# The GpSimd engine takes over the row numbers, scores and last keys, and the first batch's order changes

**Profile.** How to read it: one execution, slowest core, us unless ns; L and a number is a source line. 1 busy time by engine, 2 the same in 40 slices (tenths; PEclk the granted TensorE clock), 3 DMA queues, 4 the chain that set the end, 5 groups by cost and what they waited for, 6 DMA issues and landing times.

```text
span 236.1 us, 4922 instructions
## 1 busy us (share of the span) xinstructions
PE 213.6 (90%) x1415; PEld 182.2 (77%) x1417; DVE 149.1 (63%) x380; ACT 130.9 (55%) x329; POOL 132.7 (56%) x174
## 2 busy tenths in 40 slices
PE   4999999999996899999989999899889888599995
PEld 4879888897884798798759778677768676498794
DVE  3989689788664479879665578654456644304612
ACT  2477868776554556757873543443324542555741
POOL 3475947900888888887003456544456444546810
PEclk9999999999998899999999999999999999999999
DMA  6999999990361117216412232222231210009931
GB/s 145 335 384 260 221 213 194 160 331 11 70 177 45 45 48 189 69 48 160 99 45 56 77 80 55 79 67 66 74 88 49 68 55 9 0 4 280 297 93 44
DMA packets 30022, 28.28 MB, mean 120 GB/s; under 512 B 2580, under 2 KB 27163, under 8 KB 29361
## 3 DMA queue, kind: packets, MB, share of 16 engines
q1 hardware_dynamic: 27472, 23.77, 40.7%
q0 software_dynamic: 2528, 4.24, 5.7%
HBM read 14.28 MB, written 10.50 MB: 105 GB/s over the span
## 4 chain that ended last, share of the span: by engine, by line
PE 80%; issue 7%; DVE 4%; DMA 3%; ACT 3%; another core or an unknown queue 1%; POOL 1%; SPq 0%; ACTq 0%
PE acc L1251 11%; PE acc L1333 10%; PE big L1071 9%; PE big L1072 7%; PE big L1073 7%; PE mid L1232 6%; PE mid L1322 6%; PE acc L1131 5%; PE big L1216 4%; PE big L1219 4%; DMA ws_raw<-w_small 3%; PE big L1251 2%; PE mid L1198 2%; PE mid L1101 2%; PE acc L1092 2%
## 5 line engine op out<-in xcount | busy, mean ns | idle before, releaser
L465 POOL DMA_INDIRECT y_rows<-y,ids x47 | 46.1, 980 | 52.8 <-ACT y L1043 41.8
L457 POOL DMA_INDIRECT scratch<-rows,slot x32 | 33.5, 1046 | 17.8 <-DVE slot L689 12.7
L1251 PE MATMUL acc<-vr_all,pt 128*128 128x128 f32 x246 | 35.7, 280 | 1.8 <-ACT pt L984 1.1
L823 DVE COPY eht<-mid 128x512 f32<-128x512 f32 (+1 forms) x24 | 16.3, 680 | 31.0 <-PE mid L1322 27.9
L739 DVE TENSOR_REDUCE negmax<-big 128x1 f32<-128x128 f32 (+7 forms) x32 | 23.9, 754 | 17.7 <-PE big L1219 15.6
L1251 PEld LDWEIGHTS acc<-vr_all,pt 128*128 128x128 f32 x246 | 32.0, 194 | 3.2 <-issue 2.0
L1043 ACT COPY y<-acc 128x256 f32<-128x256 f32 (+1 forms) x24 | 8.8, 369 | 46.3 <-PE acc L1333 44.4
L1333 PEld LDWEIGHTS acc<-wed,eht 128*128 128x128 f32 x188 | 23.8, 191 | 10.8 <-issue 9.8
L969 ACT ACTIVATE prob<-big,negmax 128x128 f32<-128x128 f32 (+7 forms) x32 | 23.8, 743 | 14.6 <-DVE negmax L739 10.9
L984 ACT COPY pt<-mid 128x512 f32<-128x512 f32 (+3 forms) x48 | 22.8, 476 | 16.0 <-PE mid L1232 10.0
L1333 PE MATMUL acc<-wed,eht 128*128 x188 | 26.1, 281 | 5.3 <-DVE eht L823 4.4
(11 more groups left out here) (139 smaller groups left out, 455.6 us busy)
## 6 DMA issues: line engine op xcount, KB each, us to landing
we_raw<-w_gate_up SPq DMA_DIRECT2D x4, 1024.0 KB, 12.0
scratch<-blank SPq DMA_DIRECT2D x1, 3120.0 KB, 30.4
xe<-scratch SPq DMA_DIRECT2D x24, 130.0 KB
q_raw<-qk_all SPq DMA_DIRECT2D x8, 256.0 KB
k_raw<-qk_all SPq DMA_DIRECT2D x8, 256.0 KB
wed<-w_down SPq DMA_DIRECT2D x1, 2048.0 KB, 34.7
expert_out<-y_rows SPq DMA_DIRECT2D x8, 256.0 KB, 5.0
out<-res SPq DMA_DIRECT2D x7, 256.0 KB, 4.0
```

Of the source, the lines that this page charges most:

```text
L457: pool.indirect_dma_start(scratch, bass.IndirectOffsetOnAxis(ap=slot[:, t:t + 1], axis=0), rows[:, t, :], None).then_inc(row_sent[t % FLY] ...
L465: pool.indirect_dma_start(y_rows, bass.IndirectOffsetOnAxis(ap=ids[:, t:t + 1], axis=0), y[p % NY][:, t % 2, :], None, bounds_check=NT * P ...
L1251: last = pe.matmul(weighed(b, g, r), pt[n % 2][:, cols], v, start=kb == 0 and (r == 0 or own_bank), stop=True, skip_group_check=True)
```

**Starting point.**

| what | before |
| --- | --- |
| time, median of 3 runs | 239.07 us (237.63 to 240.81) |
| time of the profiled execution | 237.6 us |
| span of the profiled execution | 236.1 us |
| granted PE clock over the span | 0.991 |
| busy PE / DVE / ACT / POOL | 213.6 / 149.1 / 130.9 / 132.7 us |
| chain that ended last: PE / issue / DVE / DMA / ACT | 80% / 7% / 4% / 3% / 3% |

**Task.**

```python
xn  = layernorm(x)                                  # x: (4, 1024, 128), float32
# causal attention, one head, key width 64
q, k = xn @ w_q, xn @ w_k
p   = softmax(where(causal, q @ k.T * 64 ** -0.5, -inf))
att = p @ ((xn @ w_v1) @ w_v2)
# experts: 16 of them, one for each token
logits = xn @ w_router.T
score  = sigmoid(logits) * one_hot(argmax(logits))
gate, up = split((score * xn) @ gate_up_proj[e])    # 256 + 256 columns
ffn = sum over e of (up * silu(gate)) @ down_proj[e]
# a shared expert for all tokens
ffn += (silu(xn @ w_gate.T) * (xn @ w_up.T)) @ w_down.T
out = x + att + ffn
```

**Change tried.** DVE no longer copies the row numbers (`ids`) and ACT no longer copies the scores (`slot_score`) of each step: POOL does both, four steps ahead, between the two result scatters of a step. POOL also splits the last batch's keys, which DVE did in steps 4 and 6: the first 304 columns ahead of the third stage, the other 720 in 20 pieces of 36, the high part in two halves and the low part in one. DVE's split of the last queries moves from steps 5 and 7 to steps 4 and 6. In the first batch, PE makes the scores of query tile 5 ahead of the first transposes and those of tile 7 ahead of the first product with the values, DVE puts one row maximum between its last two additions, and a group of transposes waits for each exponential by itself, in all batches.

```diff
+            def keep_ids(p):
+                q = p % 2
+                pool.wait_ge(xe_loaded[q], 8 * (p - q) + 16)
+                pool.tensor_copy(ids[:, 2 * p:2 * p + 2], xe[q][:, :, ID].bitcast(U32)).then_inc(ids_kept, 1)
+            def keep_scores(p):
+                q = p % 2
+                pool.wait_ge(xe_loaded[q], 8 * (p - q) + 16)
+                if p >= NY:
+                    pool.wait_ge(eh_ready, p - NY + 1)
+                pool.tensor_copy(slot_score[:, p % NY, :], xe[q][:, :, SCORE]).then_inc(scores_kept, 1)
+            def last_keys_hi(first, stop):
+                pool.tensor_copy(k_hi[:, first:stop], k_raw[:, first:stop]).then_inc(k_hi_pieces, 1)
+            def last_keys_lo(first, stop, n):
+                pool.wait_ge(k_hi_pieces, n)
+                last = pool.tensor_tensor(k_lo[:, first:stop], k_raw[:, first:stop],
+                                          k_hi[:, first:stop].bitcast(F32), ALU.subtract)
+                if first < S // 2 <= stop or stop == S:
+                    last.then_inc(k_lo_ready, 1)
+            pool.wait_ge(raw_ready, 64 * B)
+            pool.wait_ge(s_done, FIRST + (B - 1) * BT)
+            last_keys_hi(0, K_FIRST)
+            last_keys_lo(0, K_FIRST, 1)
+            for p in range(AHEAD):
+                keep_ids(p)
+                keep_scores(p)
             for p in range(NP):
                 pool.wait_ge(ids_kept, p + 1)
                 pool.wait_ge(y_ready, p + 1)
                 for t in range(2 * p, 2 * p + used(p)):
+                    if t % 2:
+                        if p + AHEAD < NP:
+                            keep_scores(p + AHEAD)
+                            keep_ids(p + AHEAD)
+                        if k_column(p) < S:
+                            last_keys_hi(k_column(p), k_column(p) + K_PIECE // 2)
+                    elif p:
+                        if k_column(p - 1) < S:
+                            last_keys_hi(k_column(p - 1) + K_PIECE // 2, k_column(p))
+                        if 1 < p and k_column(p - 2) < S:
+                            last_keys_lo(k_column(p - 2), k_column(p - 1), 2 * p - 1)
                     pool.indirect_dma_start(y_rows, ...
...
 # DVE, first batch
                         if i == 1:
                             add_shared(NG - 3)
-                        if i == 4:
+                        if i == GT:
                             add_shared(NG - 2)
+                        if i == GT + 1:
                             add_shared(NG - 1)
...
 # DVE, between the steps of the third stage
                 if p == 4:
-                    split_k(B - 1, 0)
-                if p == 5:
                     split_q_lo(B - 1, 0)
                 if p == 6:
-                    split_k(B - 1, 1)
-                if p == 7:
                     split_q_lo(B - 1, 1)
...
-                dve.tensor_copy(ids[:, bass.ds(2 * p, 2)], xe[q][:, :, ID].bitcast(U32)).then_inc(ids_kept, 1)
...
 # ACT, rows_hi
-                if not isinstance(p, int) or p >= 3:
-                    act.wait_ge(eh_ready, p - 2)
-                act.copy(slot_score[:, m, :], xe[q][:, :, SCORE]).then_inc(scores_kept, 1)
...
 # PE, transposes
-                pe.wait_ge(exp_done, FIRST + b * BT + (g + 1) * GT)
                 for r in range(c0 // P, GT):
+                    pe.wait_ge(exp_done, FIRST + b * BT + g * GT + r + 1)
...
 # PE, first_half
                     pe.wait_ge(ranks_used, 1)
-                    transposes(b, 0)
-                else:
-                    transposes(b, 0)
+                    scores(b, GT + 1)
+                transposes(b, 0)
+                if not first:
                     scores(b, BT - 1)
                 if first:
-                    scores(b, GT + 1)
+                    scores(b, GT + 2)
                 for n in range(GT):
-                    if first and n < 2:
-                        scores(b, GT + n + 2)
-                    if first and n == GT - 1:
-                        weigh(b, n)
-                        transposes(b, n + 1)
-                        continue
...
                     if not (b == B - 2 and n == GT - 1):
                         transposes(b, n + 1)
+                    if first and n == 0:
+                        scores(b, GT + 3)
                     weigh(b, n)
...
+AHEAD = 4
+K_FIRST, K_PIECE = 304, 36
```

More of the change, by code:

```diff
@@ L51, in build @@
     EB = NE // B
+    assert (S - K_FIRST) % K_PIECE == 0
     assert NP % 6 == 0 and NE == 1 << CODE and EMB == P and BG == 2 and FC == 2 and w_gate_up.shape[2] == GC
@@ L203, in build @@
         raw_ready, q_hi_ready, q_lo_ready = sem("raw_ready"), sem("q_hi_ready"), sem("q_lo_ready")
-        k_hi_ready, k_lo_ready = sem("k_hi_ready"), sem("k_lo_ready")
+        k_hi_ready, k_lo_ready, k_hi_pieces = sem("k_hi_ready"), sem("k_lo_ready"), sem("k_hi_pieces")
         s_done, max_ready, exp_done = sem("s_done"), sem("max_ready"), sem("exp_done")
@@ L459, in _, with k_column @@
                 weights_lo(NE - GT + t // PARTS, t % PARTS)
+            def keep_ids(p):
[16 more added lines that the diff above has]
+                    last.then_inc(k_lo_ready, 1)
+            def k_column(n):
+                return K_FIRST + n * K_PIECE
+            pool.wait_ge(raw_ready, 64 * B)
[5 more added lines that the diff above has]
+                keep_scores(p)
             for p in range(NP):
@@ L970, in exp, with rows_hi @@
                                bias=negmax[:, i:i + 1], accum_out=den[:, i:i + 1]).then_inc(exp_done, 1)
-            def rows_hi(p, q, m):
+            def rows_hi(p, q):
                 act.wait_ge(xet_done, p + 1)
@@ L999, in first_half @@
                     keep_pt(b, 2)
-                    rows_hi(0, 0, 0)
+                    rows_hi(0, 0)
                     keep_pt(b, 3)
-                    rows_hi(1, 1, 1)
+                    rows_hi(1, 1)
                 else:
@@ L1053, in step @@
                 if live(p + 2, loop):
-                    rows_hi(p + 2, q, (m + 2) % NY)
+                    rows_hi(p + 2, q)
             def drain(p):
```

**After the run.** Run time went down by 1.7%.

| what | before | after |
| --- | --- | --- |
| time, median | 238.97 us (236.89 to 246.26, 10 executions) | 234.03 us (232.17 to 235.22, 10 executions) |
| span of the profiled execution | 236.1 us | 231.3 us |
| first result copy of the third stage (ACT `y`) starts | 126.45 us | 126.20 us |
| last result copy starts | 206.81 us | 200.73 us |
| last result copy to the end of the span | 29.3 us | 30.6 us |

The changed kernel takes 0.9826 of the time before (95% interval 0.978 to 0.9872). Some executions of every kernel fall into a slower state: the ratios here compare the others alone, while the medians are over all. The two traces say where the time went: the third stage starts 0.25 us sooner, is 80.36 - 74.53 = 5.8 us shorter, and the stage behind it is 1.3 us longer; together 4.8 us, as the spans say. The first batch, in which most of the gain was forecast, brings next to nothing.

The account below looks back on a forecast made before the run. The prediction took PE to end nearly every wait in both places changed, with the chain of waits on it. It summed 239.1 - 2.0 - 1.0 - 0.9 = 235.2 us, with a range from 231.0 to 239.5 us.

Parts of the forecast that it names:

- 2.0 us by its order: First batch: query tile 5's maximum, put ahead of one DVE addition, comes some 2 us sooner; 2.0 us booked.
- 1.0 us by faster products: First batch: products that ran slowly after PE's idleness run faster; 1.0 us booked, an estimate.
- Relief of DVE and ACT: Third stage: DVE and ACT lose a small copy each per step, DVE the key split; 0.9 us booked of PE's 4.4.
- POOL's added work: Third stage: scatters 2.3 us plus four small operations about 1.0 us fit barely into a 3.5 us step; nothing booked.
- The slower ending that the prediction named: Third stage: POOL sets the pace, 3.9 us for some 20 steps, 8 us more, 244 us; slower by over 2%: 0.10.

**Why the prediction was right, and for the wrong reason.**

**The main cause, which the prediction did not have.** The kernel before issued its result scatters four in a run, 1.28 us apart, and behind each run ACT picked up PE's finished products 1.0 to 2.0 us late and DVE mostly 0.6 to 0.9 us, so that every second step of the third stage took nearly 5 us (2.3 and 4.9 us by turns). The change holds the scatters 1.6 us apart on average, because POOL has other work between them. Most stops went (late result copies from 11 of 24 to 3; the longest register instruction of PE's queue, in the products with the gate weights, from 727 to 52 ns), and the third stage went from 80.4 to 74.5 us. The runs show that the spacing is the cause: idle copies between the scatters of the old kernel, which relieve no engine, took it from 238.63 to 234.09 us with distances of 1.47 and 1.60 us, from 238.66 to 229.02 us with 1.60 us everywhere, and to 227.56 us with the whole gap between the pairs; with a distance of 1.34 us it took 240.89 us and kept all its 11 late copies.

**The first batch, 2.0 us by its order and 1.0 us by faster products: nothing came of it.** This is the step that failed. The times within the batch moved in the forecast direction (the scores of tile 7 start 1.28 us sooner, not 2.0 us; DVE's idleness ahead of the row maximum, 1.53 us, which was to go, became 2.73 us, up to PE's scores), but the term was carried to the end of the kernel without asking what the third stage waits for. It needs the tokens that POOL has scattered, and the load behind POOL's 32 scatters is issued only 0.28 us sooner: PE waits for it for 0.87 us after the change, and the third stage starts 0.25 us sooner. With the new order of the first batch alone the old kernel took 239.94 us beside 238.63 us. The 1.0 us was booked for products that ran slowly after idleness. PE's idleness stayed (1.66 us before, 1.85 us after), and at its end or soon after the granted clock fell to its lower level of 1.2 GHz in both traces (0.50 from 74.9 to 78.2 us before and from 74.5 to 77.8 us after). In the profiled execution with the new order alone it was 1.00 from 74 to 78 us, and all that came of it was a longer wait of PE, 1.26 us, for the same load.

**Relief of DVE and ACT, 0.9 us in the third stage: 5.8 us measured, by another mechanism.** The forecast read "PE waits 4.4 us for DVE's copy of the transposed rows" as DVE being late with its work. The timeline before says something else: DVE stood idle for 1.22 us ahead of such a copy, and the transposes that it waited for had ended 0.94 us before it began. An engine that is idle while its input is ready by the profile isn't held up by its own work; the old kernel with idle copies alone (three and two by turns) and DVE's work unchanged gained as much as the change. No run relieves DVE and ACT without spacing the scatters, so what relief alone is worth stays open.

**POOL's added work, 3.3 us of a step of 3.5 us, with nothing booked: the size was right, its meaning wrong.** (The change has five small operations in a step, not four; they take some 1.1 us together, close to the 1.0 us of the forecast.) After the change the scatters of a step start about 3.2 us after those of the step before (156.60 and 159.81 us), twice 1.6 us. But the average of 3.5 us for a step of the kernel before held the stops: where nothing was late, steps took 2.93 us. So POOL's 3.2 us didn't fit into a step; after the change the steps came 3.24 us apart on average, as POOL's work did. That POOL's time alone sets this is not shown: with three idle copies ahead of each scatter POOL took as long, and the steps came 3.06 us apart. The slower ending that the prediction named, POOL at 3.9 us for each step and 244 us in all, did not come: its small operations took 195 to 258 ns, and no more stood between two scatters than three.

**The sum.** 235.2 us was forecast and 234.03 us measured, because two kinds of errors nearly balanced: of 3.0 us in the first batch only 0.25 us came, and the last stage, for which nothing was booked, took 1.3 us longer; in the third stage 4.9 us came that were not in the sum. The nearness of the two numbers is luck, and no support for the reasoning.

**What stays open.** First, by which path the scatters stop the others. In the trace before, PE's and SP's register instructions stand still for 0.5 to 0.73 us at such moments (in the two fastest runs single ones of SP still took up to 0.45 us), and ACT and DVE start within 0.06 us of each other; since the ends of PE's products are modelled, the trace can't say whether the product was late or only its signal. The amount of data isn't it: the stops come also where the scatters write next to nothing (0 GB/s from 200.7 to 206.6 us before, with a copy 2.00 us late). The Trainium skill, "SBUF — State Buffer", section "SBUF: two separate sides", says that on the engines' side only the port pair that DVE and POOL share causes contention, and that PE and ACT never wait on anyone. The trace does not fit a lock between DVE and POOL alone: ACT and the queues of PE and SP were held up as well. Second, why the change is 5.0 us slower than the old kernel with three idle copies ahead of each scatter, the same distance. No run takes that apart. In the profiled executions, which are 4.4 us apart, the third stage takes 4.1 us more, the last stage 1.3 us more, and the third stage starts 1.0 us sooner. The traces point at single places: a wait of 1.52 us for a token load that came late after the change, when its buffer is freed by POOL's copies, and the end of the third stage, where no small work is left to keep the scatters apart. There PE waited 1.35 and 1.36 us (after, timeline):

```profile
147.44 0.44 PE L1236 MATMUL mid<-identf,xe 128*128 128x128 f32 x2 [1.52 <-DMA xe<-scratch]
...
198.59 0.71 PE L1367 MATMUL acc<-wed,eht 128*128 x4 [1.35 <-issue]
...
200.27 0.98 POOL L510 DMA_INDIRECT y_rows<-y,ids  x1 [0.30 <-issue]
200.73 0.27 ACT L1081 COPY y<-acc 128x128 f32<-128x128 f32 x1 [1.79 <-PE acc L1367]
201.10 1.20 PE L1289 MATMUL acc<-vr_all,pt 128*128 128x128 f32 x4 [1.36 <-issue]
```

The scatter at 200.27 us follows its neighbour after 1.28 us, as all did before, and ACT's copy at 200.73 us comes 200.73 - (198.59 + 0.71) = 1.43 us after its products: the old stop, in the part of the stage that the small work does not reach. From the second of these waits on the granted clock was 0.50, the lower level of 1.2 GHz (200.8 to 204.1 us), where the last stage before began at 1.00 (206.9 to 210.2 us). At half the clock 3.3 us hold some 1.6 us less of PE's work, an estimate; that is about the 1.3 us by which the last stage became longer.

**What to carry to other kernels.**

Where an engine stands idle although the work that it waits for has ended by the profile, look at what else was issued just ahead, and at the longest register instructions of the queues, before you count the engine as too slow. Indirect transfers that POOL issues back to back can cost the engines beside it more than POOL's own time: try them further apart with idle work first, since that takes a few lines and here gave 4.6%, more than the change that moved real work. And carry a gain of an early stage to the end only after naming what the next stage waits for.

**What the runs showed of the hardware.**

Indirect scatters of up to 128 rows of 512 bytes, issued by POOL, held up the pick-up of results by ACT for 1.0 to 2.0 us when four of them started 1.28 us apart, and also at 1.34 us, even where they had next to nothing to write; at an average of 1.6 us (three idle copies ahead of every scatter, or pairs 1.29 us apart with 1.98 us between the pairs) the steps of nearly 5 us were gone, and the longest took 3.84 and 3.90 us. At 1.47 and 1.60 us by turns some stops remained. Each scatter's record takes about 0.98 us, and its first packet comes 1.54 to 2.10 us after its start (median 1.59 us, before and after).

The Trainium skill, "DMA: Bandwidth & Descriptors", section "Anatomy of one DMA — SWDGE (gpsimd) path", gives the generation of descriptors as "small, variable" and says that you can emit a lot of them before the cost shows up. This case differs: for these indirect transfers POOL was busy 0.98 us each, and issuing them four in a row instead of two made the whole kernel slower, by 238.66 - 227.56 = 11.1 us for 47 transfers.

A small operation of POOL between two scatters is cheap: 195 ns for two columns, 205 ns for 18 and 258 ns for a subtraction of 36 (128 partitions, after). Two scatters and their spacing took POOL 3.2 us in each step, more than the 2.93 us of a step in which nothing was late.
